# Score buffers chosen from a table of likely free times, jobs placed in half steps, VectorE and the sending queue in TensorE's order

### What is the reference?

```python
q, k, v = split_heads(x @ Wq), split_heads(x @ Wk), split_heads(x @ Wv)
logits = einsum('nhid,nhjd->nhij', q, k) / 8 + causal
out = einsum('nhij,nhjd->nhid', softmax(logits), v)
return merge_heads(out) @ Wo + bo
```

### What was edited?

Four things are changed. (1) `place_all` walks PE's order with three simple clocks in PE cycles (PE, ACT, DVE) and gives each item, of the three buffers, one that is free by then for the longest, or the one that will be free first. (2) The plan has two entries a step: the even one runs ahead of the scores, the odd one behind them and ahead of `weigh`. Pair 0's jobs stand in steps 0 to 14, pair 1's in 29 steps from step 14 on. A pair's second kq now comes straight after its first, and the third and fourth stand four max jobs ahead of their group's end. (3) DVE does all jobs in PE's order; ACT too. (4) SP sends job by job, to both heads of the pair. `weigh` gets an explicit wait for its values.

```diff
-CAUGHT_UP = 17
+FIRST = (14, 28)
...
-    return (kq[0:1] + top[0][:-1] + kq[1:2] + top[0][-1:] + top[1][:-2] + kq[2:3] + top[1][-2:] + top[2][:-2]
-            + kq[3:4] + top[2][-2:] + v + top[3])
+    return (kq[0:2] + top[0] + top[1][:-4] + kq[2:3] + top[1][-4:] + top[2][:-4]
+            + kq[3:4] + top[2][-4:] + v + top[3])
+
+
+def spread_jobs(plan, jobs, begin, end):
+
+    at = [begin + k * (end - begin) // len(jobs) for k in range(len(jobs))]
+    for h, job in zip(at, jobs):
+        plan[h].append(job)
+    return at
...
+    spread_jobs(plan, top[1][0:3] + kq[2:3] + top[1][3:5] + v[0:1] + top[1][5:7], 0, 4)
+    plan[4] = top[2][0:1] + shift[1:2] + top[2][1:3]
+    spread_jobs(plan, top[2][3:5] + kq[3:4] + top[2][5:] + top[3][0:1] + shift[2:3] + top[3][1:2], 5, FIRST[0])
+    spread_jobs(plan, v[1:2] + top[3][2:] , FIRST[0], FIRST[1])
+    plan[FIRST[1] + 1] += shift[3:4]
+    return FIRST[1]
...
-    begin = CAUGHT_UP
+
+    plan = {h: [] for h in range(-1, 2 * NU)}
+    begin = first_jobs(plan)
...
+        end = 2 * (pair * PAIR_UNITS + BEYOND)
+        for at, job in zip(spread_jobs(plan, jobs, begin, end), jobs):
...
 def place_all():
+    free, made = [0] * BUFS, [0] * BUFS
+    holder = [None] * BUFS
+    clock = {"pe": 0, "act": 0, "dve": 0}
+    riders = halved = 0
+    keys = {}
+    def place(what, fill, reader, drain):
+        nonlocal riders
+        b = min(range(BUFS), key=lambda b: (max(free[b], clock["pe"]), free[b]))
+        what.buf, what.turns = b, made[b]
+        what.after = holder[b].rider if isinstance(holder[b], Unit) else None
+        made[b] += 1
+        holder[b] = what
+        clock["pe"] = max(clock["pe"], free[b]) + fill
+        clock[reader] = max(clock[reader], clock["pe"] + 500) + drain
+        free[b] = clock[reader]
+        if isinstance(what, Unit) and what.rider is not None:
+            what.rider.ride, what.rider.buf = riders, b
+            riders += 1
+    def run(jobs):
+        nonlocal halved
+        for job in jobs:
+            if job.kind == "max":
+                width = sum(width for _, _, _, width in job.blocks)
+                place(job, width + 500, "dve", 5 * width + 200)
+            elif job.kind == "shift":
+                place(job, 200, "dve", 500)
+            elif job.kind in ("kq", "v"):
+                place(job, 3072, "act", 2400)
+                free[job.buf] = clock["dve"] = max(clock["dve"], clock["act"]) + 2800
+                job.place = halved
+                halved += 1
+                keys[job.kind, job.pair, job.group] = job
+    run(PLAN[-1])
+    for i in range(-2, NU):
+        if i >= 0:
+            run(PLAN[2 * i])
         if i + 2 < NU:
+            place(UNITS[i + 2], 2 * UNITS[i + 2].width, "act", 4 * UNITS[i + 2].width + 400)
+        if i >= 0:
+            run(PLAN[2 * i + 1])
+        if i > 0:
+            clock["pe"] += UNITS[i - 1].width * 5 // 3
+    return tuple({(pair, group): job for (kind, pair, group), job in keys.items() if kind == name} for name in ("kq", "v"))
+KQ, VALUES = place_all()
...
+                if u.first and u.group % 2 == 0:
+                    job = VALUES[u.head // 2, u.group // 2]
+                    pe.wait_ge(free[job.buf], job.turns + 1)
...
-                for job in PLAN[i]:
+                for job in PLAN[2 * i]:
                     run(job)
                 if i + 2 < NU:
                     scores(UNITS[i + 2])
+                for job in PLAN[2 * i + 1]:
+                    run(job)
...
+                if i > 1:
+                    high(PLAN[2 * i - 3])
                 if i > 0:
-                    high(PLAN[i - 1])
+                    high(PLAN[2 * i - 2])
...
-                if i < CAUGHT_UP:
-                    run(PLAN[i], ("kq", "v", "max", "shift"))
-                else:
-                    run(PLAN[i - 1] if i > CAUGHT_UP else [], ("kq", "v"))
-                    run(PLAN[i], ("max", "shift"))
+                run(PLAN[2 * i])
                 if i + 2 < NU and UNITS[i + 2].rider is not None:
                     place_shift(UNITS[i + 2].rider)
+                run(PLAN[2 * i + 1])
...
-                for side in range(2):
-                    kept[side] += [(2 * job.pair + side, job) for job in made]
-                    while kept[side] and (kept[side][0][0] < 3 or i >= LAST[kept[side][0][0] - 3] - 1):
-                        send(*kept[side].pop(0))
+                if i >= 0:
+                    made += [job for job in PLAN[2 * i + 1] if job.kind in ("kq", "shift")]
+                for job in made:
+                    for head in (2 * job.pair, 2 * job.pair + 1):
+                        jobs = kept.setdefault(head, [])
+                        jobs.append(job)
+                        while jobs and (head < 3 or i >= LAST[head - 3] - 1):
+                            send(head, jobs.pop(0))
+                for head, jobs in kept.items():
+                    while jobs and (head < 3 or i >= LAST[head - 3] - 1):
+                        send(head, jobs.pop(0))
```

More of the change, by code:

```diff
@@ L119, in first_jobs @@
     plan[-1] = x[0:2] + kq[0:1] + top[0] + x[2:4] + shift[0:1] + kq[1:2]
[L120 to L129, removed]
+    spread_jobs(plan, top[1][0:3] + kq[2:3] + top[1][3:5] + v[0:1] + top[1][5:7], 0, 4)
[4 more added lines that the diff above has]
+    return FIRST[1]
 def job_plan():
-    plan = {i: [] for i in range(-1, NU)}
-    first_jobs(plan)
-    begin = CAUGHT_UP
+    plan = {h: [] for h in range(-1, 2 * NU)}
+    begin = first_jobs(plan)
     for pair in range(1, PAIRS):
         jobs = pair_jobs(pair)
[L139 to L142, removed]
+        end = 2 * (pair * PAIR_UNITS + BEYOND)
+        for at, job in zip(spread_jobs(plan, jobs, begin, end), jobs):
             if job.kind == "max" and job.last:
-                carrier = next(u for u in UNITS[at + 3:] if u.last and u.rider is None)
+                carrier = next(u for u in UNITS[at // 2 + 3:] if u.last and u.rider is None)
                 assert carrier.index < pair * PAIR_UNITS + job.group * (job.group + 1) - 1
@@ L154, in place_all @@
 def place_all():
-    order = [job for job in PLAN[-1] if job.kind != "x"] + UNITS[0:2]
-    for i in range(NU):
-        order += PLAN[i]
-        if i + 2 < NU:
[L160 to L175, removed]
+    free, made = [0] * BUFS, [0] * BUFS
[16 more added lines that the diff above has]
+            riders += 1
@@ L538, in place_shift, with run @@
                     dve.tensor_copy(m.shift[:, job.group, :], m.buf[job.buf][0:8, 512:512 + P]).then_inc(ride_placed, 1)
-            def run(jobs, kinds):
+            def run(jobs):
                 for job in jobs:
-                    if job.kind not in kinds:
-                        continue
                     if job.kind == "x":
@@ L575, in _ @@
             dve.memset(m.mixed[0][HD:HD + 1, 1, :], 1.0).then_inc(ones, 1)
-            run(PLAN[-1], ("x", "kq", "v", "max", "shift"))
+            run(PLAN[-1])
             for i in range(NU):
@@ L679, in _ @@
                         .then_inc(halves, 16)
-            kept = [[], []]
+            kept = {}
             for i in range(-1, NU):
@@ L687, in _ @@
                         sp.dma_start(m.ffn_b1[:], ins["L0_ffn_b1"].rearrange("(a p) -> p a", p=P)).then_inc(early, 16)
-                made = [job for job in PLAN[i] if job.kind in ("kq", "shift")]
+                made = [job for job in (PLAN[2 * i] if i >= 0 else PLAN[-1]) if job.kind in ("kq", "shift")]
                 if 0 <= i < NU - 2 and UNITS[i + 2].rider is not None:
                     made.append(UNITS[i + 2].rider)
-                for side in range(2):
-                    kept[side] += [(2 * job.pair + side, job) for job in made]
-                    while kept[side] and (kept[side][0][0] < 3 or i >= LAST[kept[side][0][0] - 3] - 1):
-                        send(*kept[side].pop(0))
+                if i >= 0:
[9 more added lines that the diff above has]
+                        send(head, jobs.pop(0))
 ROUND = 12582912.0
```

### What did one profiled run look like?

How to read it: one execution, slowest core, us unless ns; L and a number is a source line. 1 busy time by engine, 2 the same in 40 slices (tenths; PEclk the granted TensorE clock), 3 DMA queues, 4 the chain that set the end, 5 groups by cost and what they waited for, 6 DMA issues and landing times. The chain is left out here.

```text
span 988.8 us, 25900 instructions
## 1 busy us (share of the span) xinstructions
PE 794.8 (80%) x10965; PEld 540.7 (55%) x10965; DVE 593.2 (60%) x1026; ACT 688.1 (70%) x953; POOL 623.7 (63%) x393
## 2 busy tenths in 40 slices
PE   5777888999899899989989998999996667343390
PEld 2344554666566566656655665666665555233390
DVE  5675666667566566656665665566676576565015
ACT  4356676888788788878878887888995675331262
POOL 6255765978787788978797887879003564313350
PEclk9699999999999999999999999999997997665595
DMA  5211132130131013012202301130004400030262
GB/s 158 51 34 28 23 82 61 33 82 2 34 66 33 18 35 82 2 34 55 44 3 50 81 2 34 34 65 3 3 2 133 139 1 2 0 86 21 57 197 87
DMA packets 58060, 48.31 MB, mean 49 GB/s; under 512 B 6602, under 2 KB 54344, under 8 KB 57814
## 3 DMA queue, kind: packets, MB, share of 16 engines
q1 hardware_dynamic: 56198, 43.60, 18.4%
q0 software_dynamic: 1024, 1.45, 0.5%
q10 hardware_dynamic: 720, 1.57, 0.4%
HBM read 16.64 MB, written 5.26 MB: 22 GB/s over the span
## 5 line engine op out<-in xcount | busy, mean ns | idle before, releaser
L636 POOL TENSOR_TENSOR prob_lo<-prob,prob_hi 128x896 f16<-128x896 f32 (+2 forms) x286 | 517.7, 1833 | 155.5 <-ACT prob L464 150.9
L520 DVE TENSOR_REDUCE part_max<-psum 128x2 f32<-128x1024 f32 (+1 forms) x320 | 334.9, 1063 | 153.9 <-PE psum L327 94.0
L461 ACT ACTIVATE prob_hi<-psum 128x1024 f16<-128x1024 f32 (+1 forms) x320 | 297.6, 931 | 146.5 <-PE psum L375 142.8
L464 ACT ACTIVATE prob<-psum 128x1024 f32<-128x1024 f32 (+1 forms) x320 | 297.8, 933 | 0.0
L372 PE MATMUL psum<-high 128*128 128x512 f16 (+3 forms) x640 | 226.5, 354 | 35.3 <-DVE kq L502 14.2
L395 PE MATMUL psum<-v,prob_hi 128*128 128x65 f16 x2176 | 231.6, 193 | 3.7 <-DVE prob_lo L561 3.0
L399 PE MATMUL psum<-v,prob_lo 128*128 128x65 f16 x2176 | 230.9, 194 | 0.0
L397 PE MATMUL psum<-v,prob_hi 128*128 128x64 f16 x2176 | 230.2, 192 | 0.0
L375 PE MATMUL psum<-mixed 65*128 65x512 f16 (+3 forms) x640 | 221.5, 351 | 0.0
L395 PEld LDWEIGHTS psum<-v,prob_hi 128*128 128x128 f16 x2176 | 201.3, 98 | 35.0 <-DVE prob_lo L561 10.3
L397 PEld LDWEIGHTS psum<-v,prob_hi 128*128 128x128 f16 x2176 | 200.4, 97 | 25.7 <-issue 0.6
(11 more groups left out here) (226 smaller groups left out, 1081.4 us busy)
## 6 DMA issues: line engine op xcount, KB each, us to landing
high<-kq SPq DMA_DIRECT2D x128, 128.0 KB
mixed<-kq SPq DMA_DIRECT2D x64, 128.0 KB
ew<-in_L_ffn_W SPq DMA_DIRECT2D x32, 256.0 KB, 5.0
expert_rows<-heads_out SPq DMA_DIRECT2D x1, 1032.0 KB, 7.1
e_xe<-expert_rows SPq DMA_DIRECT2D x4, 258.0 KB, 3.8
prob<-in_L_attn_x SPq DMA_DIRECT2D x4, 256.0 KB, 6.4
mixed<-shift SPq DMA_DIRECT2D x64, 1.0 KB
eb<-in_L_ffn_b SPq DMA_DIRECT2D x1, 1024.0 KB
```

The source lines that it names most:

```text
L461: act.activation(m.prob_hi[i % HI_RING][:, 0:u.width], src, ACT.Exp, scale=EXP_SCALE)
L464: act.activation(m.prob[i % PROB_RING][:, 0:u.width], src, ACT.Exp, scale=EXP_SCALE)\
L520: last = dve.tensor_reduce(m.part_max[:, g % 2, :, r, c:c + 1], src[:, :, col:col + width], AX, ALU.max)
L636: pool.tensor_tensor(m.prob_lo[i % LOW_RING][:, c], m.prob[i % PROB_RING][:, c], m.prob_hi[i % HI_RING][:, c], ALU.subtract).then_inc(low_ ...
```

### What were the times without the change?

| | |
|---|---|
| median of 3 runs | 994.16 us (993.75 to 994.36) |
| the profiled execution | 990.67 us, its span 988.8 us |
| attention's share of the span | from the start to about 748 us |
| PE, ACT, POOL, DVE busy | 794.8, 688.1, 623.7, 593.2 us |

### What did the forecast say?

Three engines near 82% hand work through three buffers, so PE's waits are what can be won. Terms sum to -28.6 us: 990.67 profiled becomes 962.1, and the median, 3.5 above, gives 966 us, range 945 to 990.

### Faster or slower?

The edit saved 3.0% of the run time.

The changed kernel takes 963.72 us (median of 4, 962.76 to 966.92) against 994.03; the ratio is 0.9701, 95% interval 0.9677 to 0.9724. The forecast was 966, range 945 to 990. The profiled execution took 962.76 us, its span 960.9.

The account below looks back on a forecast made before the run.

Parts of the forecast that it names:

- tails: Fourteen vanishing PE waits, shown short by the modelled matmul end, are worth about 0.15 us more each: -2.1 us.
- new waits: In attention: 1.5 us for weighing's explicit wait for values and 3.0 us for POOL falling behind PE's step.
- Second kq behind the first: Six periods: scores, second kq and weighing cover the first max job's wait for ACT's high half of kq: -7.7 us.
- VectorE in PE's order: Six periods: DVE frees the kq buffer earlier, ending a max job's wait; the table alone would too: -8.6 us.
- The other kq and v waits: Six periods: remaining kq waits fall from 2.2 to 1.9 us a period, v jobs unchanged: -1.8 us.
- The walk: Hand-traced timing of kq, scores, kq, weigh in a period; third scores 0.7 us late, third kq 0.4, fourth left at 0.8.
- The slower rival: DVE blocked behind ACT, each kq and v job costing PE a whole ACT pair: +8 us, 1002 us; chance 0.10.
- the prediction's sign of being wrong: DVE idle long before kq while PE waits for max buffers, or POOL releasing PE's weighing; no size given.
- Up to 157 us: First part: scores' waits for ACT shrink -9.0, pair 1's two waits -2.7, late shift of pair 0's second group -1.2 us.
- the packing: First part: pair 0's jobs in 14 steps, pair 1's over 29 instead of 26; same total, 0 us.
- the late shift: First part: pair 0's second-group shift, 2.5 us late, stands behind one max job instead of two: -1.2 us.
- The limit of three buffers: Attention: early waits stay, only first-max and kq-order waits go, half given back: -8 us, 986 us; chance 0.20.

Follow-up runs that it names:

- old packing: Changed kernel with pair 0's jobs back in steps 0 to 16, all ahead of the scores, and pair 1's in steps 17 to 42; 968.87 us.
- DVE late: Changed kernel, but VectorE does kq and v jobs one step later again, from step 15 on; 963.65 us.
- old job order: Changed kernel with each pair's jobs in the order of before, first kq directly ahead of the first max jobs; 974.60 us.
- kq and v moved: Changed kernel with the fourth kq two places later and the two v jobs three max jobs apart; 969.48 us.
- paired: Changed kernel with third and fourth kq in one step, on either side of the scores, and the two v jobs likewise; 958.41 us.

### Why was the prediction right, and where it was not?

**The total** was met within 2.3 us: -27.9 between the spans for a sum of -28.6. That it came so close is in part luck. The terms of the first part, tails included, come to -13.2, and it gave -8.7; those of the periods to -19.9, and they gave -18.0; the +4.5 for new waits did not show, and untouched code gave -1.2. The errors offset each other.

**Second kq behind the first (-7.7).** Right. The wait is gone; alone on the kernel before, the order shortens a period by 1.15, 6.9 us over six. (That is a net sum: there other kq waits shift between scores and max jobs.)

**VectorE in PE's order (-8.6), "gone twice over".** Right. Alone it takes 1.58 us off a period, 9.5 over six; the table alone removes the same wait; and with the table in place, taking VectorE's order back costs nothing.

**The other kq and v waits (-1.8).** Mis-sized. Waits of scores for kq and v fell from 16.9 to 11.1, where I had 15.1, but 6.4 us of waits for max buffers came in: 17.5, so +0.6. The walk had 0.7 us of wait behind the second kq, and there is none; it left the fourth at 0.8, and it is 1.06. It had the scores follow one max job; it overlooked that the spread puts two between them twice a period.

**The slower rival.** VectorE does stand blocked behind ScalarE, 83.3 us in the periods against 22.9 + 6.6 before:

```profile
DVE kq L541 <- ACT kq L468: 52.8, 24, 3.4
DVE v L550 <- ACT v L480: 30.5, 12, 3.7
```

With the 6.4 us of PE's waits for max buffers, both halves of the prediction's sign of being wrong stand in the trace. But they are not tied: with VectorE's kq and v late, its waits fall to 24.6 and 14.1 us, while PE's waits and the period stay. VectorE, 54.4 of 88 us busy, waits in its own queue here at no cost.

**New waits (+1.5, +3.0).** Not seen. PE's list for the periods names neither POOL nor a wait for values. (The weight loads of weighing show 48 short stretches behind issue, 10.9 us, and 1.4 us behind POOL; the matmuls wait for none of it.) The periods shortened by 18.0 us, more than the 15.7 us of listed waits that went; 2.3 over, and I had 1.8 for the tails of the twelve waits in the periods.

**Up to 157 us (-9.0, -2.7, -1.2).** The step that failed, in size and in mechanism: -8.7 for -12.9. The prediction had half steps and table break the 3.07 us chain of scores. They do shorten it, to between 2.7 and 2.9 us, with scores now waiting for max buffers. Unit 13's scores, before and after, and the two after them:

```profile
69.73 0.39 PE L372 MATMUL psum<-high 128*128 128x512 f16 x1 [0.41 <-ACT prob L464]
```
```profile
69.79 0.39 PE L404 MATMUL psum<-high 128*128 128x512 f16 x1 [0.39 <-DVE part_max L559]
...
72.49 0.39 PE L404 MATMUL psum<-high 128*128 128x512 f16 x1 [0.26 <-DVE part_max L559]
...
75.29 0.39 PE L404 MATMUL psum<-high 128*128 128x512 f16 x1 [0.40 <-DVE part_max L559]
```

But the same gain comes without either, at 3.07 us a step. From unit 13's scores to unit 40 it is 78.67 us with both (148.46 - 69.79) and 78.78 with neither (147.58 - 68.80), against 87.38 before; the granted clock is 1.00 from 50 us to unit 40 in all three. The scores' listed waits for ACT and max buffers fell from 30 us to unit 40 much as the sum had it, 11.6 + 1.0 to 1.2 + 1.8 us; with neither they are 6.7 + 2.3, and the time is the same. So these waits did not decide that stretch.

What is left to carry the early gain is the rest of the change: the packing, which I had at 0, and the orders of jobs, of VectorE, ScalarE and the sending queue. Putting the packing back costs 2.7 us or more at unit 40; each order alone, and the table alone, gives 1.0 or less. How the gain divides between packing and the orders together stays open; packing alone, and the orders of jobs and VectorE together, on the kernel before were not run.

Of the two small terms, the late shift gained 1.0 for 1.2, and with the old packing it gains nothing (after, then old packing, from 30 us on):

```profile
PE psum L404 <- DMA mixed<-shift: 1.5, 1, 1.5
...
PE psum L409 <- DMA mixed<-shift: 2.5, 1, 2.5
```

It is the only transfer that PE waits for there, so the new order of the sending queue shows no gain of its own, though no run takes it out alone. Pair 1's first-max wait went, but a kq job of pair 1 now waits 1.4 us for a kq buffer.

The clock before 48 us is a disturbance that was not separated. From 34 to 48 us it was 0.76 after, 0.51 before and 0.51 with the old packing. Five kernels run the same instructions up to unit 0 (the changed one, DVE late, old job order, kq and v moved, paired), and start it between 32.4 and 34.3 us; so some 2 us at unit 40 say nothing.

**The limit of three buffers.** This rival was wrong as a forecast of 986: the two larger waits were matters of order, and of 5.5 us a period 2.9 stayed. For the waits that are left it is open: at 260.20 and 280.81 no buffer was free, but the paired kernel loses 5.3 of the 17.5 us with the same three buffers. A fourth was not run.

**Table and half steps**, the first two things in the title, are then not where the time comes from. With jobs and VectorE in the new order, half steps without the table cost 1.3 us a period, the table repairs that, and both together are worth nothing that can be told from none (963.72 and 965.22 us; periods of 85.32 and 85.27).

### What carries over to other kernels?

Before choosing buffers more cleverly, look at each wait for a buffer: if its release stands in its engine's queue behind work that waits for the very same chain, or the consumer directly behind its producer, reordering may end it without another buffer. Test a compound change by taking each part out as well as putting each part in alone: here a part was worth 10 us alone and nothing in company. Two jobs that hold a scarce buffer long can be better placed next to each other than apart; here that was worth 0.86 us a period.

### What was not expected of the hardware?

Nothing of the engines themselves. Untouched code behind attention took from 238.8 to 243.0 us in the profiled executions of the fourteen kernels, more than several of the edits are worth.
